# Remainders of the edge attributes by accumulating transfers, attribute products in two halves

## What was changed

The row of an edge is laid out as sender, 32 attributes, receiver, where it was sender, receiver, attributes. ScalarE writes the high part negated, with a column for the word of the sender beside it, and GpSimd issues an accumulating transfer that adds this float16 block to the float32 rows in place; before that it writes -1/2048 over the sender's word, so that the low part's scaling turns it into the one of the edge count. The subtractions of VectorE are gone. The two parts lie in two blocks of 33 columns, and TensorE multiplies each block by itself, into partitions 0 to 32 and 64 to 96. eaT and the weights of the edge part grow to 97 rows, with zeros between. ScalarE takes the remainder of the first half at window 10 (it was 9) and that of the second at window 4 (it was 3).

```diff
@@ gpsimd
+            def subtract(i, par, u):
+                w0, w1_ = HALVES[u]
+                m = i * 4 + (par * 2 + u + 1)
+                if u == 0:
+                    pool.wait_ge(s_ki, i * 2 + (par + 1))
+                pool.wait_ge(s_hi, m)
+                pool.memset(raw[:, par, w0:w1_, :, SRC:SRC + 1].bitcast(F32), -1.0 / LO).then_inc(s_pad, 1)
+                pool.wait_ge(s_pad, m)
+                pool.dma_start(raw[:, par, w0:w1_].bitcast(F32).rearrange("p w k c -> p (w k c)"),
+                               eahl[:, 0, w0 * K:w1_ * K].rearrange("p n c -> p (n c)"), accum_op=ALU.add).then_inc(s_dif[u], 16)
+            for g in range(G):
+                for u in range(2):
+                    subtract(g // 2, g % 2, u)
@@ scalar
-                act.activation(eahl[:, w0 * K:w1_ * K, 0:DE], attrs(k % 2, w0, w1_), ACT.Copy).then_inc(s_hi, 1)
+                act.activation(eahl[:, 0, w0 * K:w1_ * K, 0:EA], attrs(k % 2, w0, w1_), ACT.Copy, scale=-1.0).then_inc(s_hi, 1)
...
-                act.wait_ge(s_dif, i * 4 + (k * 2 + u + 1))
-                act.activation(eahl[:, w0 * K:w1_ * K, DE:2 * DE], attrs(k % 2, w0, w1_), ACT.Copy, scale=LO).then_inc(s_lo, 1)
+                act.wait_ge(s_dif[u], i * 32 + (k * 16 + 16))
+                act.activation(eahl[:, 1, w0 * K:w1_ * K, 0:EA], attrs(k % 2, w0, w1_), ACT.Copy, scale=-LO).then_inc(s_lo, 1)
...
-                    if w == 3:
+                    if w == 4:
                         low_attrs(i, par, 1)
-                    if more and w == 9:
-                        low_attrs(i, par + 1, 0)
                     if more and w in (5, 10):
                         high_attrs(i, par + 1, w // 10)
+                    if more and w == 10:
+                        low_attrs(i, par + 1, 0)
@@ vector
-            def rest(i, k, u):
-                w0, w1_ = HALVES[u]
-                v.wait_ge(s_hi, i * 4 + (k * 2 + u + 1))
-                v.tensor_tensor(attrs(k % 2, w0, w1_), attrs(k % 2, w0, w1_), eahl[:, w0 * K:w1_ * K, 0:DE], ALU.subtract).then_inc(s_dif, 1)
...
-                    if u == 1:
-                        rest(i, par, 1)
-                    elif more and u == 2:
-                        rest(i, par + 1, 0)
@@ tensor
-                    last = pe.matmul(pea[par][0:65, w * W + j0:w * W + j1], eahl[:, ch, :], ohj[:, par, j0:j1, ch], start=False, stop=w == WG - 1 and k == K - 1)
+                    for e in range(2):
+                        last = pe.matmul(pea[par][e * D:e * D + EA, w * W + j0:w * W + j1], eahl[:, e, ch, 0:EA], ohj[:, par, j0:j1, ch], start=False, stop=w == WG - 1 and k == K - 1)
```

More of the change, by code:

```diff
@@ L55, in gnn_kernel @@
     EC = DE + 2
+    SRC = 0
+    DST = DE + 1
+    EA = DE + 1
+    ER = D + EA
     H = att_s.shape[1]
@@ L117, in gnn_kernel @@
         wts = sb("wts", [P, 6 * D], F32)
-        weS = wts[0:S1, 0:D]
+        weS = wts[0:ER, 0:D]
         w1 = wts[:, D:2 * D]
@@ L142, in gnn_kernel @@
             woff = bb("woff", [P, WG, K], F32)
-            weT = bb("weT", [D, S1], F32)
+            weT = bb("weT", [D, ER], F32)
             ki = bb("ki", [P, 2, WG, K], I32)
@@ L165, in gnn_kernel @@
             ohj = bb("ohj", [P, 2, W, NC], F16)
-            eahl = bb("eahl", [P, NC, 2 * DE + 1], F16)
+            eahl = bb("eahl", [P, 2, NC, EC], F16)
             key2 = bb("key2", [P, 2, WG, K, 2], F16)
@@ L236, in gnn_kernel @@
         g_sd = gb(2, F32)
-        g_ea = gb(2 * DE + 2, F16)
+        g_ea = gb(ER, F16)
         g_one = gb(2, F16)
-        g_tmp = gb(DE, F32)
+        g_tmp = gb(EA, F32)
         g_rows = gb(2 * D, F16)
@@ L313, in attrs @@
         def attrs(par, w0, w1_):
-            return raw[:, par].bitcast(F32).rearrange("p w k c -> p (w k) c")[:, w0 * K:w1_ * K, 2:]
+            return raw[:, par].bitcast(F32).rearrange("p w k c -> p (w k) c")[:, w0 * K:w1_ * K, 0:EA]
         def by_act(h, b, t):
@@ L502, in gnn_kernel @@
         s_hi = sem("s_hi")
-        s_dif = sem("s_dif")
+        s_pad = sem("s_pad")
+        s_dif = [sem(f"s_dif{i}") for i in range(2)]
         s_lo = sem("s_lo")
@@ L621, in _ @@
             pool.memset(one16[:], 1.0).then_inc(s_ones, 1)
+            pool.memset(weS, 0.0).then_inc(s_ones, 1)
+            pool.wait_ge(s_ones, 3)
+            pool.memset(small[0:D, 56:57], -1.0).then_inc(s_ones, 1)
+            pool.memset(small[D:P, 56:57], -1.0 / LO).then_inc(s_ones, 1)
+            pool.wait_ge(s_ones, 5)
+            pool.memset(small[D:S1, 56:57], 1.0).then_inc(s_ones, 1)
+            pool.wait_ge(s_ones, 6)
             pool.memset(row64[:], 0.0).then_inc(s_g, 1)
@@ L635, in _ @@
             pool.memset(C[:, :, NW:TP], 0.0).then_inc(s_iota, 1)
-            pool.memset(eaT[0:S1, NW:TP], 0.0).then_inc(s_iota, 1)
-            pool.memset(eahl[:, :, 2 * DE:2 * DE + 1], 1.0).then_inc(s_iota, 1)
+            pool.memset(eaT[0:ER, NW:TP], 0.0).then_inc(s_iota, 1)
+            pool.memset(eahl[:, 0, :, EA:EC], 0.0).then_inc(s_iota, 1)
             pool.wait_ge(s_iota, 10)
+            def subtract(i, par, u):
[11 more added lines that the diff above has]
+                    subtract(g // 2, g % 2, u)
             pool.wait_ge(s_x, 16)
@@ L654, in general_consts @@
                 pool.memset(g_one, 1.0).then_inc(done, 1)
-                pool.memset(g_ea, 1.0).then_inc(done, 1)
+                pool.memset(g_ea, 0.0).then_inc(done, 1)
             with pool.If(dense == 0):
@@ L706, in _ @@
                     pool.indirect_dma_start(out=g_rs[0:GE, :], out_offset=None, in_=ts_d,
-                                            in_offset=bass.IndirectOffsetOnAxis(ap=g_raw[0:GE, 0:1], axis=0)).then_inc(g_gaths, 16)
+                                            in_offset=bass.IndirectOffsetOnAxis(ap=g_raw[0:GE, SRC:SRC + 1], axis=0)).then_inc(g_gaths, 16)
                 pool.wait_ge(g_tab3, 32)
@@ L713, in _ @@
                         pool.indirect_dma_start(out=g_rs[0:GE, :], out_offset=None, in_=ts_d,
-                                                in_offset=bass.IndirectOffsetOnAxis(ap=g_raw[0:GE, 0:1], axis=0)).then_inc(g_gaths, 16)
+                                                in_offset=bass.IndirectOffsetOnAxis(ap=g_raw[0:GE, SRC:SRC + 1], axis=0)).then_inc(g_gaths, 16)
                         pool.indirect_dma_start(out=g_rd[0:GE, :], out_offset=None, in_=td_d,
-                                                in_offset=bass.IndirectOffsetOnAxis(ap=g_raw[0:GE, 1:2], axis=0)).then_inc(g_gathd, 16)
+                                                in_offset=bass.IndirectOffsetOnAxis(ap=g_raw[0:GE, DST:DST + 1], axis=0)).then_inc(g_gathd, 16)
         @block.scalar
@@ L730, in _ @@
                 act.dma_start(raw[:, 0, w0 + w], edges[bass.ds(s, SLOT), :].rearrange("(k p) c -> p k c", p=P)).then_inc(s_raw[0], 16)
-            for o_, i_ in ((weS[0:DE, :], We), (weS[DE:2 * DE, :], We), (weS[2 * DE:S1, :], be[None, :]), (w1[0:D, :], W1), (w1[D:P, :], W1)):
+            act.wait_ge(s_ones, 3)
+            for o_, i_ in ((weS[1:EA, :], We), (weS[D:S1, :], be[None, :]), (weS[S1:ER, :], We), (w1[0:D, :], W1), (w1[D:P, :], W1)):
                 act.dma_start(o_, i_).then_inc(s_w1, 16)
@@ L778, in build_group @@
                         act.wait_ge(s_wet, 1)
-                        act.activation(weT[:], bank[0:D, 6, 0:S1], ACT.Copy).then_inc(s_weT, 1)
+                        act.activation(weT[:], bank[0:D, 6, 0:ER], ACT.Copy).then_inc(s_weT, 1)
                     if w == 8 and not before_it:
                         act.wait_ge(s_ew, 1)
-                        act.activation(weS[:], bank[0:S1, 6, P:P + D], ACT.Copy).then_inc(s_weS, 1)
-                act.activation(eaT[0:S1, bass.ds((i * 2 + par) * (WG * W), WG * W)], pea[par][0:65, 0:WG * W], ACT.Copy).then_inc(s_eaev, 1)
+                        act.activation(weS[:], bank[0:ER, 6, P:P + D], ACT.Copy).then_inc(s_weS, 1)
+                act.activation(eaT[0:ER, bass.ds((i * 2 + par) * (WG * W), WG * W)], pea[par][0:ER, 0:WG * W], ACT.Copy).then_inc(s_eaev, 1)
             positions(0, 0)
@@ L789, in _ @@
             act.wait_ge(s_w1, 5 * 16)
+            act.wait_ge(s_ones, 6)
             act.activation(w1[D:P, :], w1[D:P, :], ACT.Copy, scale=1.0 / LO).then_inc(s_wes, 1)
-            act.activation(weS[DE:2 * DE, :], weS[DE:2 * DE, :], ACT.Copy, scale=1.0 / LO).then_inc(s_wes, 1)
+            act.activation(weS, weS, ACT.Identity, scale=small[0:ER, 56:57]).then_inc(s_wes, 1)
             build_group(0, 0, True, False)
@@ L1040, in keys @@
                         v.wait_ge(s_ohj, i * 2 + k)
-                    v.tensor_scalar(ki[:, 0], edge[:, :, :, 0], 7, None, ALU.arith_shift_right).then_inc(s_kt, 1)
-                    c.add(v.tensor_tensor(dl16[:], edge[:, :, :, 1], woff[:], ALU.subtract))
-                    v.tensor_scalar(ki[:, 1], edge[:, :, :, 0], 127, None, ALU.bitwise_and).then_inc(s_ki, 1)
```

(43 more changed lines are left out.)

2 lines of the change are left out of this document (1 added, 1 removed).

## The program it belongs to

```python
# x [3125, 64], src and dst [100000] (sorted by dst), edge_attr [100000, 32]
x = layernorm(x + propagate(x, src, dst))            # 10 hops over the graph
# the layer that uses the edges' attributes:
msg = x[src] + (edge_attr @ We + be)
agg = segment_sum(msg, dst)                          # per receiving node
h = (agg + x) @ W1 + b1
h = relu(batchnorm(h)) @ W2 + b2
x = layernorm(x + h)
x = layernorm(x + two_hops(x, src, dst))
x = layernorm(x + attention(x, src, dst))            # 4 heads
```

## Where the time went without the edit

| | |
|---|---|
| time, median of 3 runs | 1183.71 us (1183.54 to 1184.78) |
| span of the profiled execution | 1192.7 us |
| TensorE busy (products; weight loads) | 1109.8 us; 1010.2 us |
| VectorE busy | 860.9 us |
| ScalarE busy | 628.0 us |
| GpSimd busy | 59.6 us |
| 132,816 packets of the edges' loads | 12.6% of 16 DMA engines |

### One profiled run, no edit

How to read it: one execution, slowest core, us unless ns; L and a number is a source line. 1 busy time by engine, 2 the same in 40 slices (tenths; PEclk the granted TensorE clock), 3 DMA queues, 4 the chain that set the end, 5 groups by cost and what they waited for, 6 DMA issues and landing times.

```text
span 1192.7 us, 39122 instructions
## 1 busy us (share of the span) xinstructions
PE 1109.8 (93%) x16122; PEld 1010.2 (85%) x16122; DVE 860.9 (72%) x2330; ACT 628.0 (53%) x1172; POOL 59.6 (5%) x106
## 2 busy tenths in 40 slices
PE   7887777779999999999999899999999999999996
PEld 4776666669999999999984799679989989998885
DVE  5988999986444443444471643689999999999997
ACT  2767777760000000000011411489999999999996
POOL 1000000001111111111000011100000000000000
PEclk9768999899999999999999899999999999999999
DMA  5544555420000000000000000000000000000010
GB/s 78 72 65 66 75 77 76 67 59 2 3 3 3 2 3 2 2 3 2 3 2 1 2 3 2 2 25 13 24 13 24 13 24 13 25 13 24 13 29 13
DMA packets 135932, 28.06 MB, mean 24 GB/s; under 512 B 132609, under 2 KB 133093, under 8 KB 135778
## 3 DMA queue, kind: packets, MB, share of 16 engines
q1 hardware_dynamic: 132816, 25.25, 12.6%
q10 hardware_dynamic: 2962, 0.58, 0.3%
HBM read 24.97 MB, written 0.85 MB: 22 GB/s over the span
## 4 chain that ended last, share of the span: by engine, by line
PE 67%; DVE 9%; ACT 1%; issue 1%; ACTq 0%; DVEq 0%
PE bank L2042 33%; PE bank L2172 15%; PE bank L2168 7%; DVE Mr L1603 3%; PE bank L1979 3%; PE bank L2238 3%; PE bank L1971 2%; PE bank L1784 1%; DVE Mr L1613 1%; PE bank L2128 1%; ACT Mr L966 1%; PE bank L2064 1%; DVE F L1487 0%; PE bank L1963 0%; DVE spare L1559 0%
## 5 line engine op out<-in xcount | busy, mean ns | idle before, releaser
L2042 PE MATMUL bank<-GH,C 128*128 128x128 f16 x7100 | 397.7, 219 | 0.0
L2042 PEld LDWEIGHTS bank<-GH,C 128*128 128x128 f16 x7100 | 396.9, 98 | 0.1
L2172 PE MATMUL bank<-F,Mr 128*128 128x260 f16 (+1 forms) x2538 | 315.2, 258 | 6.8 <-DVE Mr L1613 3.6
L2172 PEld LDWEIGHTS bank<-F,Mr 128*128 128x128 f16 x2538 | 211.0, 97 | 27.6 <-DVE Mr L1613 4.4
L1603 DVE TENSOR_TENSOR Mr<-Mr,C 128x640 f16<-128x640 f16 x461 | 212.2, 488 | 21.4 <-ACT Mr L966 19.3
L814 ACT ACTIVATE plo<-bank 128x256 f32<-128x256 f32 (+1 forms) x84 | 30.2, 361 | 360.1 <-PE bank L2042 346.0
L1234 DVE TENSOR_TENSOR S<-bank,plo 128x256 f32<-128x256 f32 (+1 forms) x84 | 33.1, 394 | 208.6 <-ACT plo L814 206.9
L2168 PE MATMUL bank<-FN,C 128*128 128x130 f16 x1850 | 177.4, 220 | 0.3
L966 ACT ACTIVATE Mr<-cold,eaT 128x640 f16<-128x640 f32 x231 | 172.0, 820 | 9.2 <-PE bank L2172 7.1
L966 ACT ACTIVATE Mr<-eaT 128x640 f16<-128x640 f32 x230 | 171.2, 819 | 7.1 <-PE bank L2172 6.0
L1832 PE MATMUL bank<-ohk,ohp 128*128 128x100 f16 (+3 forms) x1452 | 124.3, 226 | 54.1 <-DVE ohp L1068 34.2
(11 more groups left out here) (275 smaller groups left out, 1039.0 us busy)
## 6 DMA issues: line engine op xcount, KB each, us to landing
raw<-in_edges_dram SPq DMA_DIRECT2D x237, 68.0 KB, 2.4
cold<-minus_dram SPq DMA_DIRECT2D x10, 320.0 KB, 3.4
eaT<-minus_dram SPq DMA_DIRECT2D x9, 320.0 KB, 3.3
xs<-in_x_dram SPq DMA_DIRECT2D x1, 800.0 KB, 4.3
out_dram<-xs SPq DMA_DIRECT2D x4, 160.0 KB
raw<-in_edges_dram ACTq DMA_DIRECT2D x5, 68.0 KB, 3.2
dsts<-in_dst_dram SPq DMA_DIRECT2D x1, 240.0 KB
dsts<-in_dst_dram ACTq DMA_DIRECT2D x1, 180.0 KB
```

The source lines that it names most:

```text
L2042: last = pe.matmul(bank[:, b, jj * 2 * D:(jj + 1) * 2 * D], C[:, t, (t0 + jj) * P:(t0 + jj + 1) * P], GH[:, par, t, :], start=t == 0 and j ...
L2172: return pe.matmul(bank[:, k, a_:z_], Mr[:, mi % RB, j * P:(j + 1) * P], F[:, t, a_:z_], start=start, stop=t == T - 1)
```

## On the chip

The edit cost 8.1% of the run time.

The changed kernel takes 1283.28 us (median of 4 runs, 1274.0 to 1283.57) against 1183.62 us before: the ratio is 1.0806, with a 95% interval of 1.0758 to 1.0855. It is 100 us slower, and the range of the prediction ended at 1207.

A forecast was written before the change was run, and what follows sets the result against it. VectorE was taken to bound the building of C at about 10.5 us a set; 9.7 us after saves about 17 us over 21 sets, less 3 and 2 at the start, stated as net about 11: 1173 us, range 1155 to 1207.

The forecast's parts named there:

- VectorE bounds the set, and the subtractions are off it: Building of C: VectorE bounds a set at about 10.5 us; without two subtractions, 2.2 us a set, it would allow about 8.4.
- TensorE needs 9 to 9.5 us a set: TensorE in building C: 44 more, shorter pairs a set at 40 to 60 ns add 1.8 to 2.6 us to about 7.
- The transfer has about 4.5 us of room and needs about 4: Between ScalarE's high-part and remainder passes: five windows, about 4.5 us, cover a transfer of up to 418 KB, about 4 us.
- The seam: Between two sets: some of today's waits remain, so a set takes 9.7 us, 0.8 us less than before.
- The start, 3 us for the transfer and 2 for set-up: Paid once at the start: the first remainder waits 3 us more for its transfer; tables, weights and zeros may add 2 us.
- The forecast on the other side: A 6 us transfer makes ScalarE stand at each remainder: set about 11.5 us, time about 1207 us; chance of slower 0.40.

## Afterwards

### Why the prediction was wrong

**The main cause.** The change puts a wait of TensorE at the seam of every set, for the low parts of the next one. TensorE's granted clock falls to half in or just after such waits, and with the narrow products it mostly does not come back before the next seam: it was at 0.50 from 59 to 277 us, with TensorE busy for 202.5 of these 218 us. From 60 to 300 us the clock is 0.52 (0.92 before). A window takes 1.16 us where it takes 0.76 at full clock, which is 4.4 us in each set of 11 windows, and the idle time is 1.1 us more; so TensorE, which was idle for 17 us of 60 while VectorE bounded the set, now sets the pace itself. A set went from 10.79 us in the trace of before (10.3 where its clock was full) to 14.56; 21 of them are 79 us, and the start is 9.

The runs show it: the kernel with the products in two halves, but with VectorE's subtractions and ScalarE's old places, took 1185.0 us, against 1183.6 before; with the new places of ScalarE's passes besides, and no transfer at all, it took 1236.3 to 1264.7 us in four runs; narrow products with transfers at the old places took 1268.5. With idle products put at the seam of the changed kernel the clock rose to 0.82 and the time fell by 24 us, in spite of the added work.

The clock is not all of it. In the kernel with idle products at the seam, four sets at full clock took 11.6 to 12.9 us, against 10.3 before, and TensorE still stood for the low parts at the end of each. As an estimate from these, about 2 us a set, some 40 of the 100 us, are the transfer's chain and would stay if the clock never fell.

**VectorE bounds the set, and the subtractions are off it.** Right. VectorE fell from 60 busy us of 60 to 36.5 of 60, and its other operations did not slow (the one-hot ohk took 464 ns in the mean, 485 before).

**TensorE needs 9 to 9.5 us a set.** Right as a cost at full clock (11 windows of 0.76 us are 8.4, the opening and the edge part come on top), wrong as the time. The shorter pairs were put at 40 to 60 ns; at full clock the window went from about 0.59 to 0.76 us, 43 ns for each added pair. Run at half clock the same set needs 12.8 us for its windows. The prediction took the full clock for granted, although the trace of before held stretches at 0.50 up to 113 us and again from 222 to 239; by the estimate above this is the step that made some 50 us of loss into 100.

**The transfer has about 4.5 us of room and needs about 4.** This failed, and first. The chain is the high pass (0.86 us), GpSimd's write over the sender's word and its issue, the flight (4.1 us from the start of the issue to landing) and the low pass (0.87): 6.6 us from the start of the high pass to TensorE's opening of the set, in the run with transfers and wide products. From the end of the high pass to the start of the low one it was 4.8 us, where the prediction had about 4; and the five windows that were to hide it, put at 4.5 us, are 3.8 at full clock. The high pass of the first half waits for six windows, 4.5 us at 0.76, so even at full clock a set needs about 11.1 us (an estimate from these rows), more than the 10.3 us of a set that VectorE bounds; the sets measured at full clock, with idle products at the seam, took 11.6 to 12.9. A kernel that made the high parts earlier, into a second buffer, to give each transfer six or seven windows, took 1250.9 us, and a set of it at full clock took 10.87 us. Without any fall of the clock there was nothing to gain in any of these.

The Trainium skill, "DMA: Bandwidth & Descriptors", section "Anatomy of one DMA — SWDGE (gpsimd) path", has a fit for the time of a transfer issued by GpSimd, in us: 2.0 plus the bytes divided by 436,000. For 408 KB an estimate by it is 3.0 us. The trace shows 4.1 us for this accumulating one, and the measurement decides.

**The seam.** The prediction took "some of today's waits" there, 0.2 to 0.7 us a set in its sum, and priced nothing for the new places of ScalarE's passes. With narrow products and no transfer, the two passes back to back left TensorE idle for 1.06 us at the opening of a set at half clock. The kernel before with these places alone took 1200.6 us, 17 more, in another way: there TensorE did not stand at the opening, but VectorE stood 16.8 us for ScalarE's high parts (10.3 in the trace of before), and the clock was 0.89.

**The start, 3 us for the transfer and 2 for set-up.** The direction was right, the size not: 8.9 us to the first eviction of eaT. ScalarE's first low pass began at 22.38 us before and at 29.00 after, having stood 6.42 us for a transfer in flight beside the first loads of rows. Two smaller slips: that low pass had waited 0.47 us for VectorE before, not 0.98, and the terms of the sum (17 less 3 and 2) give 12 us and not 11.

**The forecast on the other side.** A longer latency with ScalarE standing at each low pass was named, at 11.5 us a set and 1207 us, for a transfer of 6 us where 4.8 were measured from pass to landing. The mechanism was right: with wide products and transfers ScalarE stood 1.81 us and TensorE 3.27 at the seam. What is missing to 1283 us, 76, is in the main the fall of the clock, which it left out (47 us as an estimate: 14.56 less about 12.3 us a set at full clock, over 21 sets).

The Trainium skill, "TensorE: Matmul & The Clock Gate", section "What's actually happening", says of the clock that "the default state is throttled, and activity releases the throttle". The runs agree in direction: added products at the seam raised the clock from 0.52 to 0.82. Activity alone did not release it here: TensorE shows 13.9 busy us of 15 and stays at 0.50.

**What stays open.** What keeps the clock down is not settled: the narrowness of the products, the number of pairs, or the slower set. With the same new places and no transfer, four wide products a window gave 0.89 and eight narrow ones 0.55 (in a run of 1262 us); eight wide ones with the new places were not run. With the old places, eight wide ones kept the clock in seven of ten runs and took 1219 to 1225 us in three, at a mean clock of 0.94 to 0.95 (0.99 in the seven). Nor does a wait of 1.1 us hold the clock down every time: in the changed kernel it came back at 48.6 and at 277.3 us, in sets that had opened with just such waits. How much time each part costs can't be added up either: on top of the narrow products the transfers cost 84 us, the places 51 to 80, and both together 98, because either one is enough to open the gap.

### What to carry to other kernels

Before moving work off the busiest engine into a transfer, add the whole chain from producer to consumer (pass, issue, flight, pass) and set it against the room in the faster loop that you hope for, not in today's. Look at the granted clock in the trace before: where it already falls in places, a new idle gap of 1 us a loop on TensorE can cost far more than itself, by the clock of the whole loop. When a change comes with a reordering made to give it room, run the reordering alone; here it cost 17 us on the old kernel and 51 to 80 on top of the narrow products.

### What the runs showed of the hardware that was not expected

- The clock can take two lasting courses. The run with narrow products and the old places was at 0.50 from 28 us, met a seam without idle time, was at 1.00 from 38 us and stayed there; with the new places it met 1.05 to 1.09 us of idle time at every 14.8 us, at the seam, and was still at 0.50 13 sets later. Repeats of that one kernel differed by 28 us, and those of the kernel before with each attribute product made twice by 41 us, without a new place or a transfer.
- Going from four pairs of load and product of 65 columns to eight of 33 lengthened a window by 0.17 us at full clock (0.59 to 0.76) and by 0.13 us at half (1.03 to 1.16): the added pairs do not cost twice as much at half the clock.
- GpSimd's issue of an accumulating transfer over 128 partitions took 0.86 us in the median of 44 (850 to 877 ns, and 1176 ns for the first), with VectorE busy beside it. From the start of that issue to landing it was 4.1 us for 408 KB and 3.3 us for 340 KB in the median, with the DMA engines busy for 0.56 to 0.66 of the time, these transfers included; the longest, among the first loads of rows, took 6.4 us.
